# Causal mask of the exponentials on GpSimd, products two groups behind, and another order on TensorE

**Profile.** One profiled execution on the slowest core, in us unless ns is written; L12 is line 12 of the kernel. 1 busy time (PEld: TensorE's weight loads), 2 busy tenths in 40 slices (PEclk: granted clock), 3 DMA queues, 4 the chain that ended last, 5 costly groups with the idle time before them and its releaser, 6 DMA issues. The chain is left out here.

```text
span 2865.0 us, 51268 instructions
## 1 busy us (share of the span) xinstructions
PE 2633.9 (92%) x16384; PEld 1618.5 (56%) x16385; DVE 1562.8 (55%) x2843; ACT 1065.5 (37%) x2153; POOL 658.7 (23%) x1022
## 2 busy tenths in 40 slices
PE   3999999999999999999999999999999999917997
PEld 2654665447554765466545755475547654516886
DVE  2566446644564356644664557445663566436665
ACT  2245323541345224532454144523452244313333
POOL 2111131213111221122121311122112310133665
PEclk9999999999999999999999999999999999958999
DMA  8422152314331242315231433134221421035443
GB/s 289 117 77 89 38 164 70 94 53 127 104 97 49 71 141 71 101 35 153 70 92 56 134 93 104 45 98 122 79 82 52 131 69 60 23 128 167 146 147 113
DMA packets 131006, 282.95 MB, mean 99 GB/s; under 512 B 33026, under 2 KB 42242, under 8 KB 128452
## 3 DMA queue, kind: packets, MB, share of 16 engines
q1 hardware_dynamic: 100920, 208.62, 24.0%
q0 software_dynamic: 28304, 70.64, 8.2%
q10 hardware_dynamic: 1536, 0.53, 0.1%
HBM read 133.04 MB, written 47.53 MB: 63 GB/s over the span
## 5 line engine op out<-in xcount | busy, mean ns | idle before, releaser
L638 ACT ACTIVATE probs<-score 128x512 f32<-128x512 f32 (+3 forms) x1536 | 690.3, 489 | 815.5 <-PE score L944 512.9
L695 DVE TENSOR_REDUCE tile_max<-maxp 128x1 f32<-128x512 f32 (+3 forms) x1072 | 679.6, 659 | 499.2 <-PE maxp L929 346.9
L940 PE MATMUL score<-q_stack,k_stack 97*128 97x512 f32 (+2 forms) x1536 | 548.9, 411 | 17.5 <-ACT probs L638 16.2
L880 PE MATMUL proj<-xt,w_qk 128*128 128x512 f32 x1536 | 460.8, 415 | 65.6 <-DMA w_qk<-w_qk_parts 49.8
L924 PE MATMUL maxp<-k_stack,q_stack 96*128 96x512 f32 (+2 forms) x1360 | 461.1, 393 | 3.8 <-DVE tile_max L695 3.4
L924 PEld LDWEIGHTS maxp<-k_stack,q_stack 96*128 96x128 f32 x1360 | 238.3, 191 | 296.1 <-issue 218.8
L940 PEld LDWEIGHTS score<-q_stack,k_stack 97*128 97x128 f32 x1536 | 291.1, 195 | 195.0 <-ACT probs L638 178.4
L880 PEld LDWEIGHTS proj<-xt,w_qk 128*128 128x128 f32 x1536 | 282.5, 194 | 122.9 <-DMA w_qk<-w_qk_parts 49.5
L962 PE MATMUL y_ps<-probs,v 128*32 128x512 f32 (+3 forms) x3072 | 328.4, 499 | 8.9 <-DVE rows L719 7.9
L962 PE MATMUL den_ps<-probs,ones_f 128*32 128x512 f32 (+3 forms) x3072 | 326.5, 497 | 0.0
L377 POOL DMA_DIRECT2D q_stack<-parts x256 | 126.6, 505 | 535.6 <-DVE parts L682 533.5
(11 more groups left out here) (138 smaller groups left out, 2296.2 us busy)
## 6 DMA issues: line engine op xcount, KB each, us to landing
w_qk<-w_qk_parts SPq DMA_DIRECT2D x64, 512.0 KB, 3.7
q_stack<-w_vo_parts SPq DMA_DIRECT2D x16, 2048.0 KB, 7.8
q_stack<-parts SPq DMA_DIRECT2D x512, 64.0 KB, 2.4
k_stack<-parts SPq DMA_DIRECT2D x512, 64.0 KB, 2.4
got<-dispatched SPq DMA_DIRECT2D x75, 257.0 KB, 2.7
xt_raw<-x_t SPq DMA_DIRECT2D x32, 512.0 KB, 4.5
q_stack<-parts POOLq DMA_DIRECT2D x256, 64.0 KB, 2.4
k_stack<-parts POOLq DMA_DIRECT2D x256, 64.0 KB, 2.3
```

What stands on the lines that cost most here:

```text
L638: nc.scalar.activation(probs[:, 4 * (n % 2) + h, c:BANK], score[h % 2][:, c:BANK], ACT.Exp, scale=SCALE).then_inc(exp_done.sem, 1)
L695: nc.vector.tensor_reduce(tile_max[:, j, heads[0]:heads[-1] + 1, qb], tiles, AX.X, ALU.max)\
L880: mm = nc.tensor.matmul(proj[bank][:, :], w_qk[:, o, ws, k, :], xt[:, xs, k, t * BANK:(t + 1) * BANK], start=c == 0, stop=c == 3 * KT - 1)
L940: mm = nc.tensor.matmul(score[h % 2][:, c0:BANK], k_st[u % SETS][0:3 * DH + 1, h, kb * P:(kb + 1) * P], q_st[u % SETS][0:3 * DH + 1, h, t ...
```

**Timings so far.**

| what | before |
|---|---|
| median of 3 runs | 2859.61 us |
| the profiled execution | 2866.99 us |
| its span | 2865.0 us |
| TensorE matmul busy (PE) | 2633.9 us (92%) |
| TensorE weight load busy (PEld, overlaps PE) | 1618.5 us (56%) |
| VectorE busy (DVE) | 1562.8 us (55%) |
| ScalarE busy (ACT) | 1065.5 us (37%) |
| GpSimd busy (POOL) | 658.7 us (23%) |
| mean granted TensorE clock | 0.972 |

**Task.**

```python
Q, K, V = x @ W_Q.T, x @ W_K.T, x @ W_V.T          # split into 16 heads of 32
attn = einsum('bhqd,bhkd->bhqk', Q, K) / sqrt(32)
attn = where(tril(ones(S, S)), attn, -inf)
y = einsum('bhqk,bhkd->bhqd', softmax(attn), V)
x = layernorm(x + y.reshape(B, S, 512) @ W_O.T)
```

**Patch.** The diagonal mask of the key-major scores leaves TensorE: GpSimd sets the masked exponentials to zero in `probs`, two heads at a time, and the products wait for it. `probs` holds three groups, and products and sums run two groups behind the scores, across units too; copies and divisions on ScalarE and VectorE move accordingly. GpSimd, which had sent its share of the projected tiles and cut the low parts of x as soon as they were there, does so at given groups (`SENT_AT`, `SPLIT_AT`). On TensorE the order in a group becomes: maximum tiles, a score, then in turn a piece of a projection or the products (sums). In `max_tile` each mask follows its own matmul. The scratch for dynamic DMA is set to 8192.

```diff
+PROBS = 3
+LAG = PROBS - 1
-        probs = sb("probs", [P, 8, BANK])
+        probs = sb("probs", [P, 4 * PROBS, BANK])
+        SENT_AT = {4: (0, 1), 6: (2,), 11: (3,)}
+        SPLIT_AT = {4: (0, 1), 6: (2,), 11: (3,)}
...
+        def share(due, h):
+            return due[len(due) * h // 4:len(due) * (h + 1) // 4]
+        def diagonal(j):
+            t, kb = SCORE_GROUPS[j]
+            return kb * P >= t * BANK
...  GpSimd
+                def keep_causal(u, j):
+                    t, kb = SCORE_GROUPS[j]
+                    n = GROUPS * u + j
+                    c = column(kb, t)
+                    for h in (0, 2):
+                        pool.wait_ge(exp_done.sem, exp_done.at(b, 4 * n + h + 2))
+                        hold(pool, held_pool)
+                        block = probs[:, 4 * (n % PROBS) + h:4 * (n % PROBS) + h + 2, c:c + P]
+                        nc.gpsimd.affine_select(out=block, in_=block, compare_op=ALU.is_ge, fill=0.0, base=0,
+                                                pattern=[[0, 2], [1, P]], channel_multiplier=-1)\
+                            .then_inc(probs_masked.sem, 1)
-                send(b, 2)
-                hold(pool, held_pool)
-                weighed(pool, b, GROUPS)
-                hold(pool, held_pool)
-                send(b, 3)
-                for k in range(0 if last else KT):
-                    split_low(k, xt_high.at(b, k + 1))
+                for u in range(UNITS):
+                    for j in range(GROUPS):
+                        if diagonal(j):
+                            keep_causal(u, j)
+                        if u + 2 < UNITS:
+                            if u and j == HALF0:
+                                weighed(pool, b, GROUPS)
+                                hold(pool, held_pool)
+                            for i in SENT_AT.get(j, ()):
+                                send(b, u + 2, i)
+                        if u == 2 and not last:
+                            for k in SPLIT_AT.get(j, ()):
+                                split_low(k, xt_high.at(b, k + 1))
+                        if u == UNITS - 1:
+                            for tb in HIGH_GROUP.get(j, ()):
+                                low_y(tb)
...  ScalarE
-                        if n >= 2:
-                            weighed(act, b, n - 1)
+                        weighed(act, b, max(n - PROBS + 1, 0))
...  TensorE, max_tile
-                    if diag is not None:
-                        for place in range(len(heads)):
+                        if diag is not None:
                             mm = nc.tensor.matmul(bank[:, place * cols + diag:place * cols + diag + P], ident_b[:, :], mask_qk[:, :],
                                                   start=False, stop=True, skip_group_check=True)
...  score_tile
-                    if kb * P >= t * BANK:
-                        mm = nc.tensor.matmul(score[h % 2][:, c:c + P], ident_b[:, :], mask_kq[:, :],
-                                              start=False, stop=True, skip_group_check=True)
...  weigh
                     if not sums_too:
                         pe.wait_ge(exp_done.sem, exp_done.at(b, 4 * (n + 1)))
+                        if diagonal(j):
+                            pe.wait_ge(probs_masked.sem, probs_masked.at(b, masks_up_to(u, j)))
...  the loop over the groups
-                        work = [(lambda p=p: project(b, u + 2, p // 3, third(p % 3)), 4) for p in made]
-                        tile = [(lambda h=h: score_tile(u, j, h), 1) for h in range(4)]
-                        if j:
-                            sums, products = [[(lambda sums_too=s: weigh(u, j - 1, sums_too), 4)] for s in (True, False)]
-                        else:
-                            sums, products = [], []
-                        work = work[0:1] + tile[0:2] + products + tile[2:3] + work[1:2] + tile[3:4] + sums
-                        total, passed, laid = sum(w for _, w in work), 0, 0
-                        for do, share in work:
-                            do()
-                            passed += share
-                            upto = len(maxed) * passed // total
-                            for i in maxed[laid:upto]:
+                        n = GROUPS * u + j
+                        for h in range(4):
+                            for i in share(maxed, h):
                                 max_tile(u + 1, i)
-                            laid = upto
+                            score_tile(u, j, h)
+                            if h % 2 == 0:
+                                for p in made[h // 2:h // 2 + 1]:
+                                    project(b, u + 2, p // 3, third(p % 3))
+                            elif n >= LAG:
+                                weigh(n - LAG, h == 3)
...
-                    weigh(u, GROUPS - 1, False)
-                    weigh(u, GROUPS - 1, True)
+                for n in range(UNITS * GROUPS - LAG, UNITS * GROUPS):
+                    weigh(n, False)
+                    weigh(n, True)
...
-    nc = bacc.Bacc("TRN2", target_bir_lowering=False, num_devices=1)
+    nc = bacc.Bacc("TRN2", target_bir_lowering=False, num_devices=1, dynamic_dma_scratch_size=8192)
```

More of the change, by code:

```diff
@@ L177, in attend @@
         mask_qk = sb("mask_qk", [P, P], BF16)
-        mask_kq = sb("mask_kq", [P, P], BF16)
         before_b = sb("before_b", [P, P], BF16)
@@ L228, in attend @@
         HALF0 = BANK // P
+        DIAGONAL = HALVES * HALF0
         setup_dma = sem("setup_dma")
@@ L250, in attend @@
         exp_done = signal("exp_done", UNITS * STILES)
+        probs_masked = signal("probs_masked", UNITS * 2 * DIAGONAL)
         probs_used = signal("probs_used", UNITS * GROUPS)
@@ L364, in attend, with masks_up_to @@
         assert len(SCORE_GROUPS) == GROUPS
+        def diagonal(j):
+            t, kb = SCORE_GROUPS[j]
+            return kb * P >= t * BANK
+        def masks_up_to(u, j):
+            return 2 * (DIAGONAL * u + sum(map(diagonal, range(j + 1))))
         block = ctx.enter_context(nc.Block())
@@ L481, in _ @@
             link(nc.gpsimd.memset(mask_qk[:, :], MASKED))
-            link(nc.gpsimd.memset(mask_kq[:, :], MASKED))
             link(nc.gpsimd.memset(half_neg[:, :], -0.5))
@@ L489, in _ @@
                                          base=0, pattern=[[1, P]], channel_multiplier=-1))
-            link(nc.gpsimd.affine_select(out=mask_kq[:, :], in_=mask_kq[:, :], compare_op=ALU.is_gt, fill=0.0,
-                                         base=0, pattern=[[-1, P]], channel_multiplier=1))
             link(nc.gpsimd.affine_select(out=before_b[:, :], in_=ones_b[:, :], compare_op=ALU.is_gt, fill=0.0,
@@ L506, in _, with send, low_y @@
             nc.gpsimd.memset(small[:, :, :], 0.0).then_inc(setup_done, 1)
[L508 to L513, removed]
-            def one_pass(b, last):
+            def send(b, u, i):
+                send_tile(pool, b, u, i // HALVES, i % HALVES, range(SP_BLOCKS, 3), pool_in, held_pool)
+            for i in range(4):
+                send(None, 0, i)
+            def one_pass(b, last):
+                def keep_causal(u, j):
[9 more added lines that the diff above has]
+                            .then_inc(probs_masked.sem, 1)
+                def low_y(tb):
+                    pool.wait_ge(y_high.sem, y_high.at(b, tb + 1))
+                    nc.gpsimd.tensor_tensor(parts[:, tb % 2, LO, :], rows[:, tb, 0:D],
+                                            parts[:, tb % 2, HI, :].bitcast(F32), ALU.subtract)\
+                        .then_inc(y_low.sem, 1)
                 wait_last_batch(pool, b, proj_full)
                 hold(pool, held_pool)
-                send(b, 1)
+                for i in range(4):
+                    send(b, 1, i)
                 wait_job(pool, b, proj_full, ("v", 6))
@@ L521, in one_pass @@
                 hold(pool, held_pool)
-                send(b, 2)
-                hold(pool, held_pool)
-                weighed(pool, b, GROUPS)
-                hold(pool, held_pool)
-                send(b, 3)
-                for k in range(0 if last else KT):
-                    split_low(k, xt_high.at(b, k + 1))
[L529 to L533, removed]
+                for u in range(UNITS):
[14 more added lines that the diff above has]
+                                low_y(tb)
+                for tb in range(QUARTER, ROWT):
+                    low_y(tb)
                     if tb in (QUARTER + 1, ROWT - 1):
@@ L539, in one_pass @@
                             .then_inc(rstd_ready.sem, 1)
-                if not last:
-                    send(b, 0)
+                for i in range(0 if last else 4):
+                    send(b, 0, i)
                 pool.wait_ge(dest_ready.sem, dest_ready.at(b, 1))
@@ L621, in one_pass @@
                     for j, (t, kb) in enumerate(SCORE_GROUPS):
-                        if u and j == 0:
-                            copy_sums(2 * u - 1)
```

(32 more changed lines are left out.)

**Estimate beforehand.** The prediction took TensorE's own queue to set the pace in the attention units: 2859.6 - 123 (masks) - 10 (ScalarE waits) + 26 (alternation) + 64 (stalls) = about 2817 us, range 2755 to 2872 us.

**Outcome.** Slower: a run takes 5.2% more time than it did.

The changed kernel takes 3010.06 us (median of 10 runs, 3001.47 to 3021.55) against 2859.94 us of the kernel before in the same session (10 runs). The ratio is 1.0522, 95% interval 1.0502 to 1.0543: 5.2% slower, 150 us.

What follows compares the result with a forecast made beforehand.

Steps and rivals of the forecast that it cites:

- The late send gives 16 stalls of about 4 us, 64 us: At the start of two in four units, TensorE waits for GpSimd's late share of the fourth projected tile: 64 us added.
- Masks taken off TensorE give back 123 us, 0.12 us each: In the attention units, 1024 mask matmuls leave TensorE, each worth 0.04 + 0.08 us: 123 us saved.
- Alternating masks of the maximum tiles cost 26 us: In the row-maximum tiles on TensorE, 320 tile heads lose their back-to-back masks, 0.08 us each: 26 us added.
- GpSimd's masks have slack and aren't waited for: GpSimd's masks on the exponentials have two groups of slack and should cause no waits; no time in the sum.
- The longer lag saves about 10 us of waits for ScalarE: On TensorE, the products' longer lag and the scores' spacing take away small waits for ScalarE: an estimated 10 us saved.
- The strongest way to the other side: Exposed weight load not won back: masks return 41 us against 90 us of stalls and alternation, about 2909 us; slower 0.16.
- the rivals: Exposed weight load not won back, about 2909 us; or stall hidden, about 2753 us; slower by over 0.3% had 0.16.

**Why the prediction was wrong.**

The main cause of the slowdown is that GpSimd sends its share of a unit's fourth tile only behind the last mask of the running unit. TensorE then stands for 4.0 us at the start of 16 units, and its granted clock falls to half after it. With that one send moved from group 11 to group 8 and all else as in the changed kernel, the kernel took 2854.35 us in place of 3010.06 us; with such a late send alone added to the kernel before, that one went from 2863 to 3042.84 us.

- *The late send gives 16 stalls of about 4 us, 64 us.* The stalls were exactly that: 16 waits, 63.6 us. But the step that failed is the next one, unspoken: the sum added 64 us as if a stall cost its own length. In the trace the granted clock goes from 1.00 to 0.50 with each of the 16 stalls and stays there while TensorE works again, for 3 to 10 us at the border into the second unit of a pass and 18 to 23 us at the border into the third. Moving the send took away 64 us of waits and gave back 156 us. Over the whole span the lower clock lengthened the busy time by an estimated 169 us, against 36 us before.
- *Masks taken off TensorE give back 123 us, 0.12 us each.* Right in kind, too large: without these masks the kernel before took 82 us less (2781.34 us), 0.08 us per mask. The 0.12 us was read at a mask of a row-maximum tile, not at one of the 1024, and one price was put on all. By the starts in the traces with and without them, the 472 masks between two scores cost 0.04 to 0.05 us each, the 400 ahead of products 0.155 us, and 0.12 us holds only for the 72 between a 512-column score and a maximum tile. TensorE's busy time, as it would be at full clock, fell by 93 us; some 12 us of this went to idle time and to the clock.
- *Alternating masks of the maximum tiles cost 26 us.* Right: with the old order put back beside the earlier send, the kernel took 2831.88 against 2854.35 us, 22.5 us less (19 us when each is taken against the kernel before of its own session).
- *GpSimd's masks have slack and aren't waited for.* Right for the masks (no wait of TensorE names them). But the prediction looked at GpSimd only as something that may come late, not as a neighbour of VectorE. GpSimd's cut of x (the subtraction that leaves the low part of the next sequence's x) now runs for two parts in a row, at the time when VectorE divides; one multiplication there takes 2.25 us in place of 0.29 us, TensorE waits 3.0 us for the maxima behind it, and the clock falls again. With the cut shortened to 16 of 1024 columns, beside the earlier send, the time went from 2854.35 to 2807.04 us. This wasn't in the sum.
- *The longer lag saves about 10 us of waits for ScalarE.* About half: the waits of scores for exponentials fell from 16.2 to 11.2 us; those of the products for VectorE's copy of y fell too, from 7.9 to 1.7 us. Against it the waits for VectorE's maxima grew from 3.4 to 41.7 us, about 21 us of it in seven waits beside the cuts. With the cuts short these seven were gone and 30.8 us of shorter waits were left, whose cause was not taken apart.
- *The strongest way to the other side* named a mask worth 0.04 us, 41 us in all, and 2909 us. The price holds between two scores, but the masks gave twice the 41 us, and the loss came from the clock, which the rivals didn't contain.

Together, with each profiled span split into TensorE's idle time, the busy time that the lower clock added and the busy time at full clock: work at full clock -76 us, idle time +81 us, lower clock +133 us, which is the +138 us between the profiled executions. The single runs tell the same: late send 156, cuts of x 47, alternation 22, less 82 for the masks, makes 143 of the 150 us, though effects measured one by one need not add up. The changed scratch for dynamic DMA was not tried by itself; GpSimd's sends took 498 ns to issue against 497 before and landed after 2.3 us in both.

**What to carry to other kernels.**

Where TensorE sets the pace, price a new stall of some microseconds with what the clock loses after it, read from the granted clock of the profile, and not with its length alone: here 64 us of stalls were worth 156 us. When a producer's work is moved behind a later event, follow it to the first wait of the consumer that needs it, and place it at the earliest point that is free; one number in a table of positions was worth 156 us here. And when GpSimd gets new work or new places for old work, look at what VectorE does beside it: a multiplication of two SBUF operands stretched from 0.29 to 2.25 us here. A short matmul is priced by what follows it: the same mask cost 0.04 to 0.05 us between two scores and 0.155 us ahead of products.

**What the runs showed of the hardware.**

- After a stall of 4.0 us the granted clock of the changed kernel was 0.50 (1.2 GHz), but not for the same time. In one pass, at the border into the second unit, where projections stand between the scores, it was at 0.50 in 504 to 508 us, 0.84 in the next 4 us and then 1.00. At the border into the third, where there are no projections, it stayed at about 0.50 from 568 to 588 us. The length of the stall doesn't explain this: with the send moved early, the seven waits of 3.0 us in third units came with 10 to 17 us at 0.50. Why the clock came back later there is open. The Trainium skill, "TensorE: Matmul & The Clock Gate", section "HAM oscillation — how this bites in real kernels", tells of a kernel whose waits for DMA between bursts of matmuls throttle the engine again each time; the 16 stalls here agree with it, a stretch at 0.50 following each.
- A multiplication of 128 x 128 from two SBUF operands on VectorE took 2.25 us in place of 0.29 us beside a GpSimd operation of 2.4 us on 1024 columns. The Trainium skill, "GPSIMD Engine Reference", section "Specifications", states that GpSimd shares its SBUF interfaces with VectorE and contends with instructions of two SBUF inputs; the trace agrees. VectorE's maxima, which read PSUM, kept their 0.68 to 0.69 us beside it. The kernel before has a milder case, once in a pass: 1.37 us beside a GpSimd operation of 1.30 us.
- A bf16 mask of 128 columns, 0.23 us long in the trace, moved the start of the next score by 0.04 to 0.05 us and that of the products by 0.155 us.
